# VectorE takes both units of a score pair in one step, and the three engine tables are new: a two-phase vision kernel on one core

## The chip, the cores and the metric

The kernel runs on one core of a Trainium2 chip. The metric is device microseconds of one execution; lower is better. A core has TensorE (PE: matmuls and transposes into PSUM; its weight loads are listed as PEld), VectorE (DVE), ScalarE (ACT), GpSimd (POOL) and a queue that issues transfers (SP). Each engine runs its own list of instructions in order, and they wait for each other by semaphores.

## What is computed

The input is 32 images of 56 x 56 tokens with 32 channels, float32. Two layers follow each other.

```
# window phase, twice (t = 0, 1); t = 1 rolls the image by 3 and masks
h = wmsa(window_partition(layer_norm(x)))   # 7 x 7 windows, 4 heads of 8 channels, softmax
x = x + window_reverse(h)
x = x + ffn(layer_norm(x))                  # 32 -> 128 -> 32, gelu
# linear phase
t = t + linear_attention(ln(t))             # 16 heads of 32, elu features times cos and sin
t = t + mixture(ln(t))                      # 8 experts, the 2 best by a softmax router
```

In `wmsa`, each query's scores over the 49 keys of its window lose their maximum, are exponentiated, transposed and multiplied with the values.

## The kernel before, in words

The tokens of an image are cut into four groups (g) of 14 rows, which lie in the four 32-row strips of the partitions; most tiles are 128 partitions by 392 tokens, one half (j = 0, 1) of each group. PSUM has four banks for the window phase (`wbank`) and four for the linear phase (`lbank`). Image i's window phase runs together with image i - 1's linear phase. The first image's window phase and the last image's linear phase run alone, so 31 stretches are merged.

The work of each phase is a list of steps, 93 for the window phase and 153 for the linear phase. Every engine walks the steps in the same order and issues what it has to do for each. In a merged stretch the tables `AFTER_PE`, `AFTER_ACT` and `AFTER_DVE` say, for each window step, how many linear steps the engine takes behind it; each engine has its own table. They are constants in the source. GpSimd has no linear work.

Window steps, for each t: `center`, `norm`, `scale` (layer norm; ScalarE squares and forms the inverse root, VectorE scales into `xh`), `qk`, `v`, then for each half j eleven `scores` steps u = 0 to 10 and a `tail`, then `proj`, `center`/`norm`/`scale` again, `hidden` and `ffn`. The list begins with `load`, in which TensorE transposes the image and ScalarE copies it into `xw` in two parts; the first window `center` needs both. The linear list begins with `center` and `norm` of the previous image, which read `xl`.

A unit is one group's four windows in one score bank (8 score blocks of 49 keys in 113 partitions); a half has 8 units. TensorE issues the scores of units u and u + 1 together, in step u for even u, into window banks 0 and 1, after both were read for the pair before. VectorE takes for each unit the maximum (`mx`, L1164) and the difference (`pr`, L1166), before in the unit's own step. ScalarE exponentiates unit u in step u + 1 (L956). TensorE transposes it in step u + 2 into window bank 2 ("pt", L692), and ScalarE copies that into `pts` (L959); the next transposes need the copy done. In steps 6 and 10 four units are multiplied with the values (`vbd`), and VectorE normalises the result in step 7 (`normalise`) and in `tail`.

Linear steps: `center`, `norm`, `scale`, `parts` (VectorE splits `lxh` into three bf16 parts, which transfers lay out for TensorE), `turn`, `key` 0 to 29 (a feature matmul, ScalarE's exponential, VectorE's `kf`, and products in odd steps), `state` (ScalarE copies g), and for each half `query` 0 to 17 (exponential, VectorE's `qf` L1245, products in steps 5, 9, 13, 17), `denom`, `rparts`, `spread` 0 to 17 (a broadcast matmul, VectorE's multiply L1255, products; in step 17 VectorE's two `yt` L1260), `mix`; then a second `center`/`norm`/`scale`, `gate` 0 to 5 (the router, on VectorE), `expert` 0 to 9 for each half (VectorE's multiply L1281, products), `out`, `store`. Key and query matmuls rotate over three banks, spread matmuls over two, and a bank is filled again once VectorE is done with it.

Of the kernel before, what the change touches and what calls it, by code (L numbers as in the profile page):

```python
# [16 lines left out]
ALU = mybir.AluOpType  # L17
ACT = mybir.ActivationFunctionType
AX_X = mybir.AxisListType.X
# [9 lines left out]
WTOK = WIN * WIN  # L29
HALF = WIN * SIDE  # L30
WCOLS = SIDE // WIN
HEADS, DH = 4, 8
# [11 lines left out]
PAIRQ = 113  # L44
PAIRS = WCOLS // 2
UNITS = GROUPS * PAIRS // 2
# [173 lines left out]
def linear_fills():  # L220

    f, ring = [], 0
    for s in linear_steps():
# [40 lines left out]
        elif s[0] == "store":  # L264
# [2 lines left out]

AFTER_PE = (4, 1, 0, 1, 0, 2, 1, 0, 0, 3, 2, 2, 2, 1, 1, 2, 1, 0, 3, 1, 4, 2, 0, 3, 0, 2, 1, 3, 0, 0, 2, 2, 2, 4, 1,  # L270
            2, 1, 0, 1, 1, 2, 0, 0, 2, 2, 4, 4, 3, 2, 1, 0, 0, 1, 3, 2, 2, 2, 3, 1, 4, 0, 2, 1, 2, 5, 2, 3, 2, 3, 1,
            1, 2, 0, 2, 0, 0, 3, 1, 0, 2, 0, 0, 0, 1, 1, 3, 5, 3, 9, 3, 0, 0, 0)
AFTER_ACT = (4, 0, 0, 0, 2, 0, 0, 0, 0, 0, 11, 0, 1, 1, 1, 1, 0, 2, 2, 2, 3, 3, 1, 0, 2, 2, 2, 1, 1, 0, 2, 1, 7, 0, 4,
             0, 0, 0, 0, 1, 2, 0, 0, 1, 4, 1, 0, 0, 2, 0, 3, 0, 1, 13, 1, 0, 5, 1, 2, 2, 0, 6, 0, 0, 11, 0, 0, 0, 2,
             0, 3, 1, 2, 0, 2, 0, 0, 0, 1, 2, 5, 0, 0, 8, 1, 1, 1, 3, 4, 5, 0, 0, 0)
AFTER_DVE = (3, 0, 0, 5, 0, 0, 0, 1, 0, 3, 3, 0, 2, 0, 3, 1, 0, 2, 2, 4, 2, 2, 0, 0, 2, 2, 0, 0, 2, 3, 0, 1, 9, 0, 0,
             1, 0, 0, 0, 3, 3, 0, 0, 3, 5, 2, 2, 2, 0, 4, 1, 1, 0, 3, 1, 3, 2, 1, 3, 0, 4, 2, 1, 4, 0, 4, 4, 2, 2, 2,
             2, 1, 1, 0, 2, 1, 1, 0, 1, 0, 1, 1, 1, 2, 1, 1, 6, 1, 2, 11, 0, 0, 0)


def merged_steps(after=AFTER_PE):

# [7 lines left out]
def build(nc, x, weights, consts, out):  # L290
# [4 lines left out]
    with ctx:  # L295
        def sb(name, shape, dt=F32):
            return ctx.enter_context(nc.sbuf_tensor(name, shape, dt))
# [29 lines left out]
        mx = sb("mx", [PAIRQ, 2, 2 * HEADS])  # L327
        pr = sb("pr", [PAIRQ, 4, 2 * HEADS * WTOK])
# [67 lines left out]
        mx_ready, d_ready, p_ready, pts_ready = sem("mx_ready"), sem("d_ready"), sem("p_ready"), sem("pts_ready")  # L396
# [16 lines left out]
        def nth(n, per, k):  # L413

            return n * per + k + 1
# [60 lines left out]
        def w_filled(eng, n, name):  # L476

            bank, k = wplace[name]
            eng.wait_ge(w_full[bank], nth(n, wfills[bank], k))
            return wbank[bank]  # L480
# [114 lines left out]
        def _(pe):  # L595
# [314 lines left out]

            run(pe, window, linear, AFTER_PE)

        @block.scalar
        def _(act):
# [101 lines left out]

            run(act, window, linear, AFTER_ACT)

        @block.gpsimd
        def _(pool):  # L1020
# [23 lines left out]

            run(pool, window, linear, AFTER_PE)

        @block.vector
        def _(dve):
            V = nc.vector
# [11 lines left out]
            for t in range(2):  # L1061
                p = wbank[0][:, 8 * t:8 * t + 8]
# [62 lines left out]
            def window(n, s):  # L1125
                kind = s[0]
                if kind == "scale":
                    _, t, ffn, j = s
                    no = norm_no(t, ffn, j)
                    dve.wait_ge(rstd_ready, nth(n, 8, no))  # L1130
                    bank = wbank[wplace[("xc", t, ffn, j)][0]]
                    dst, src, by = xh[:, j, 0:HALF], bank[:, 0:HALF], rs[:, j, :]
                    if not ffn:
                        dst = single(xh[:, j, :])
                        src, by = (ap.rearrange("p (w q) -> p w q", q=WTOK) for ap in (src, by))
                    V.scalar_tensor_tensor(out=dst, in0=src, scalar=W(f"g{'f' if ffn else 'a'}{t}"), in1=by, op0=ALU.mult, op1=ALU.mult).then_inc(xh_ready, 1)  # L1136
                    if not ffn:

                        dve.wait_ge(xh_ready, nth(n, 8, no))
                        both = xh[:, j, :].rearrange("p (w i q) -> p w i q", i=2, q=WTOK)  # L1140
                        V.tensor_copy(both[:, :, 1, :], both[:, :, 0, :]).then_inc(xdup_ready, 1)
                elif kind == "qk":
                    _, t, j = s
                    bank = w_filled(dve, n, ("k", t, j))
                    V.tensor_scalar(ks[:, j, :], bank[:, 0:HALF], bias[:, t, 1:2], None, ALU.add).then_inc(ks_ready, 1)  # L1145
                elif kind == "v":
                    _, t, j = s
                    for v in range(2):
                        bank = w_filled(dve, n, ("v", t, j, v))
                        pairs = bank[0:2 * WTOK, :].rearrange("p (a b d) -> p a b d", b=2, d=2 * DH)  # L1150
                        for i in range(2):
                            for hp in range(2):
                                last = V.tensor_scalar(vbd[:, j, 16 * v:16 * v + 16, 32 * hp + DH * i:32 * hp + DH * i + DH],  # L1153
                                                       pairs[:, :, hp, DH * i:DH * i + DH],
                                                       C("vmask", 2 * WTOK)[:, i:i + 1], None, ALU.mult)
                        last.then_inc(vbd_ready, 1)
                elif kind == "scores":
                    _, t, j, u = s
                    if u < UNITS:

                        no = (2 * t + j) * UNITS + u
                        bank = w_filled(dve, n, ("s", t, j, u))
                        sc = bank[0:PAIRQ, 0:2 * HEADS * WTOK].rearrange("p (a k) -> p a k", k=WTOK)
                        V.tensor_reduce(mx[:, u % 2, :], sc, AX_X, ALU.max).then_inc(mx_ready, 1)  # L1164
                        dve.wait_ge(mx_ready, nth(n, 4 * UNITS, no))
                        V.tensor_tensor(pr[:, u % 4, :].rearrange("p (a k) -> p a k", k=WTOK), sc,  # L1166
                                        mx[:, u % 2, :].unsqueeze(2).broadcast_to([PAIRQ, 2 * HEADS, WTOK]), ALU.subtract)\
                            .then_inc(d_ready, 1)
                    if u == BATCH_STEPS[0] + 1:
                        normalise(n, t, j, 0)  # L1170
                elif kind == "tail":
                    normalise(n, s[1], s[2], 1)
                elif kind == "proj" or kind == "ffn":
                    _, t, j = s
                    tokens = slice(j * HALF, (j + 1) * HALF)
                    bank = w_filled(dve, n, ("proj" if kind == "proj" else "y", t, j))
                    add = bias[:, t, 3:4] if kind == "proj" else W(f"b2{t}")
                    leaves = kind == "ffn" and t == 1
                    V.scalar_tensor_tensor(out=(xl if leaves else xw)[:, tokens], in0=bank[:, 0:HALF], scalar=add, in1=xw[:, tokens],  # L1179
                                           op0=ALU.add, op1=ALU.add).then_inc(xl_written if leaves else x_updated, 1)  # L1180
# [157 lines left out]

            run(dve, window, linear, AFTER_DVE)

# [136 lines left out]
```

## Time and profile before

| | us |
|---|---|
| median of three runs (6665.19 to 6671.69) | 6669.53 |
| the profiled execution | 6661.23 |
| its span, first to last instruction | 6659.4 |
| mean granted TensorE clock in it | 0.975 |

The clock is a share of TensorE's full 2.4 GHz; 0.5 is its other level, 1.2 GHz. In the timeline a row is a run of like instructions of one engine: start, time to the end of the last, engine, line, operation, out<-in, form and count; the brackets hold the engine's idle time just before and what ended it. L597 is the helper through which all matmuls go. An fp32 matmul is listed as two instructions, a transpose or a bf16 matmul as one.

### The profile page before, as it was taken

The numbers are of one execution on the slowest core, as the hardware profiler recorded it, in microseconds if no ns is written. First come the engines' busy times: TensorE is split into PE (matmuls) and PEld (weight loads), VectorE is DVE, ScalarE is ACT, GpSimd is POOL, SyncE is SP. The second block draws the span as 40 slices with busy tenths as digits, with TensorE's granted clock in tenths as the row PEclk, the third lists the DMA queues.
The fourth block names the chain that finished last, engine by engine and source line by source line (L and its number), as shares of the span: only waits on it lengthen the run. The fifth ranks groups of instructions, "written<-read, shape, count | busy, mean of one in ns | idle before, by whom it ended". The sixth has DMA issues, their size and how long they took to land.

```text
span 6659.4 us, 137396 instructions
## 1 busy us (share of the span) xinstructions
PE 6012.5 (90%) x57524; PEld 3092.4 (46%) x57524; DVE 4612.6 (69%) x9656; ACT 3483.1 (52%) x6721; POOL 411.8 (6%) x164
## 2 busy tenths in 40 slices
PE   5899999998999999999999999999999899999996
PEld 3444444444444444444444444444444444444442
DVE  4577676677776776776776776767767767767775
ACT  2555555555555545555545555455555555555552
POOL 0000000000000000000000000000000000000000
PEclk8899999999999999999999999999999999999998
DMA  1000000000000000000000000000000000000000
GB/s 48 8 23 23 16 14 18 23 23 23 11 13 23 23 23 17 17 13 23 23 23 15 9 23 23 23 21 14 13 23 23 23 16 15 17 23 23 20 11 22
DMA packets 93112, 131.13 MB, mean 20 GB/s; under 512 B 22092, under 2 KB 75468, under 8 KB 91992
## 3 DMA queue, kind: packets, MB, share of 16 engines
q1 hardware_dynamic: 92504, 122.34, 7.4%
q8 instruction: 465, 7.62, 0.5%
q14 instruction: 143, 1.17, 0.1%
HBM read 19.48 MB, written 12.85 MB: 5 GB/s over the span
## 4 chain that ended last, share of the span: by engine, by line
PE 72%; DVE 19%; ACT 5%; issue 2%; DMA 0%; SPq 0%; DVEq 0%; ACTq 0%
PE lbank L597 36%; PE wbank L597 30%; PE wbank L692 6%; DVE pr L1166 2%; DVE mx L1164 2%; DVE qf L1245 2%; DVE vbd L1153 2%; DVE qf L1281 2%; ACT pts L959 1%; ACT xw L934 1%; DVE xl L1179 1%; DVE lrs L1198 1%; DVE lxparts L1202 1%; ACT lrs L984 1%; ACT lrs L986 1%
## 5 line engine op out<-in xcount | busy, mean ns | idle before, releaser
L1255 DVE TENSOR_TENSOR qf<-qf,lbank 128x392 f32<-128x392 f32 x1024 | 537.6, 559 | 403.6 <-PE lbank L597 394.3
L959 ACT ACTIVATE pts<-wbank 98x392 f32<-98x392 f32 x1024 | 508.7, 497 | 476.3 <-PE wbank L692 471.7
L989 ACT ACTIVATE ex<-lbank,cst 112x512 f32<-112x512 f32 x896 | 583.3, 685 | 327.5 <-PE lbank L597 327.4
L1038 POOL TENSOR_TENSOR kbd<-ks,cst 128x1568 f32<-128x1568 f32 x128 | 359.2, 2827 | 5991.0 <-DVE ks L1145 5991.0
L996 ACT ACTIVATE ex<-lbank,cst 128x392 f32<-128x392 f32 x1024 | 558.3, 586 | 322.0 <-PE lbank L597 322.0
L1164 DVE TENSOR_REDUCE mx<-wbank 113x8 f32<-113x392 f32 x1024 | 574.1, 561 | 213.2 <-PE wbank L597 207.3
L1231 DVE SCALAR_TENSOR_TENSOR kf<-ex,lbank 112x512 f32<-112x512 f32 x896 | 578.6, 684 | 197.1 <-ACT ex L989 195.4
L956 ACT ACTIVATE pr<-pr 113x392 f32<-113x392 f32 x1024 | 540.4, 528 | 307.4 <-DVE pr L1166 303.9
L597 PE MATMUL wbank<-xh,wts 128*128 128x392 f32 x1536 | 568.3, 510 | 101.2 <-DVE xh L1136 72.1
L692 PE MATMUL wbank<-cst,pr 113*98 113x113 f32 x4096 | 603.9, 270 | 45.4 <-ACT pts L959 44.6
L1245 DVE SCALAR_TENSOR_TENSOR qf<-ex,lbank 128x392 f32<-128x392 f32 x1024 | 528.1, 559 | 128.1 <-ACT ex L996 123.8
L1166 DVE TENSOR_TENSOR pr<-wbank,mx 113x392 f32<-113x392 f32 x1024 | 580.2, 567 | 35.3
L692 PEld LDWEIGHTS wbank<-cst,pr 113*98 113x98 f32 x4096 | 404.9, 129 | 384.2 <-ACT pts L959 199.9
L597 PE MATMUL wbank<-kbd,qs 32*49 32x196 f32 x8192 | 481.5, 338 | 47.8 <-DVE pr L1166 36.7
L597 PE MATMUL lbank<-lxparts,headsel 128*128 128x392 bf16 x2048 | 453.4, 333 | 55.7 <-DVE lxparts L1215 48.4
L970 ACT ACTIVATE hs<-wbank,bias 128x392 f32<-128x392 f32 x512 | 290.2, 588 | 370.6 <-PE wbank L597 350.2
L597 PE MATMUL lbank<-kf,xs 112*64 112x512 f32 x1792 | 483.3, 618 | 0.7 <-DVE kf L1231 0.7
L597 PEld LDWEIGHTS wbank<-xh,wts 128*128 128x128 f32 x1536 | 284.1, 193 | 329.8 <-DVE xh L1136 101.6
L940 ACT ACTIVATE rs<-wbank 128x392 f32<-128x392 f32 x256 | 123.5, 495 | 523.3 <-PE wbank L597 521.0
L597 PEld LDWEIGHTS wbank<-kbd,qs 32*49 32x49 f32 x8192 | 265.6, 120 | 280.0 <-DVE pr L1166 169.9
L597 PE MATMUL lbank<-qf,ms 128*64 128x392 f32 x2048 | 393.6, 505 | 1.6 <-DVE qf L1255 1.6
L597 PE MATMUL lbank<-xsa,wsa 128*128 128x392 bf16 x1024 | 341.1, 333 | 39.8 <-DVE qf L1245 38.9
(160 smaller groups left out, 9193.1 us busy)
## 6 DMA issues: line engine op xcount, KB each, us to landing
qf<-lxh SPq DMA_DIRECT2D x512, 98.0 KB, 2.2
xsa<-lxparts SPq DMA_DIRECT2D x512, 49.0 KB, 1.9
xin<-x_dram SPq DMA_DIRECT2D x32, 392.0 KB, 4.5
xsb<-lxparts SPq DMA_DIRECT2D x256, 49.0 KB, 1.9
out_dram<-yo SPq DMA_DIRECT2D x32, 392.0 KB, 3.2
qf<-weights_dram SPq DMA_DIRECT2D x1, 1600.0 KB, 6.3
qf<-consts_dram SPq DMA_DIRECT2D x1, 1536.0 KB, 10.6
cst<-consts_dram SPq DMA_DIRECT2D x1, 1434.0 KB, 7.4
```

Of the source, the lines that this page charges most:

```text
L597: return nc.tensor.matmul(dst, lhsT, rhs, start=start, stop=stop)
L692: last = nc.tensor.transpose(bank[0:2 * WTOK, k * 128:k * 128 + PAIRQ], pr[:, (u - 2) % 4, k * 2 * WTOK:(k + 1) * 2 * WTOK], ident[0:PAIRQ ...
L956: nc.scalar.activation(pr[:, (u - 1) % 4, :], pr[:, (u - 1) % 4, :], ACT.Exp).then_inc(p_ready, 1)
L959: nc.scalar.activation(pts[:, (u - 2) % PTS_SLOTS, :, :, :].rearrange("p a b (m q) -> p (a b) m q", m=2), bank[0:2 * WTOK, :].rearrange("p ...
L989: nc.scalar.activation(ex[0:TILE, s[1] % 3, :], bank[0:TILE, :], ACT.Exp, bias=C("minus1", TILE)).then_inc(e_ready, 1)
L996: nc.scalar.activation(ex[:, u % 3, 0:HALF], bank[:, 0:HALF], ACT.Exp, bias=C("minus1")).then_inc(e_ready, 1)
L1038: nc.gpsimd.tensor_tensor(kbd[:, j, :, :, :], ks[:, j, :].rearrange("p (w q) -> p w q", q=WTOK).unsqueeze(2).broadcast_to(wide), C("headma ...
L1164: V.tensor_reduce(mx[:, u % 2, :], sc, AX_X, ALU.max).then_inc(mx_ready, 1)
L1166: V.tensor_tensor(pr[:, u % 4, :].rearrange("p (a k) -> p a k", k=WTOK), sc, mx[:, u % 2, :].unsqueeze(2).broadcast_to([PAIRQ, 2 * HEADS, ...
L1231: V.scalar_tensor_tensor(out=kf[:, k % 4, :], in0=ex[0:TILE, k % 3, :], scalar=1.0, in1=lbank[lplace[("zk", k)][0]][0:TILE, :], op0=ALU.mi ...
L1245: V.scalar_tensor_tensor(out=qf[:, u, :], in0=ex[:, u % 3, 0:HALF], scalar=1.0, in1=lbank[lplace[("zq", j, u)][0]][:, 0:HALF], op0=ALU.min ...
L1255: V.tensor_tensor(qf[:, u, :], qf[:, u, :], bank[:, 0:HALF], ALU.mult).then_inc(qn_ready, 1)
```

## The change

VectorE's part of a `scores` step changes. At an even u it now takes maximum and difference of unit u and then of unit u + 1; at an odd u it takes none. Its normalisation in step 7 stays. All three tables are replaced, with other numbers of linear steps behind each window step; the steps themselves, their order within a phase and all instructions stay.

```diff
-AFTER_PE = (4, 1, 0, 1, 0, 2, 1, 0, 0, 3, 2, 2, 2, 1, 1, 2, 1, 0, 3, 1, 4, 2, 0, 3, 0, 2, 1, 3, 0, 0, 2, 2, 2, 4, 1,
-            2, 1, 0, 1, 1, 2, 0, 0, 2, 2, 4, 4, 3, 2, 1, 0, 0, 1, 3, 2, 2, 2, 3, 1, 4, 0, 2, 1, 2, 5, 2, 3, 2, 3, 1,
-            1, 2, 0, 2, 0, 0, 3, 1, 0, 2, 0, 0, 0, 1, 1, 3, 5, 3, 9, 3, 0, 0, 0)
-AFTER_ACT = (4, 0, 0, 0, 2, 0, 0, 0, 0, 0, 11, 0, 1, 1, 1, 1, 0, 2, 2, 2, 3, 3, 1, 0, 2, 2, 2, 1, 1, 0, 2, 1, 7, 0, 4,
-             0, 0, 0, 0, 1, 2, 0, 0, 1, 4, 1, 0, 0, 2, 0, 3, 0, 1, 13, 1, 0, 5, 1, 2, 2, 0, 6, 0, 0, 11, 0, 0, 0, 2,
-             0, 3, 1, 2, 0, 2, 0, 0, 0, 1, 2, 5, 0, 0, 8, 1, 1, 1, 3, 4, 5, 0, 0, 0)
-AFTER_DVE = (3, 0, 0, 5, 0, 0, 0, 1, 0, 3, 3, 0, 2, 0, 3, 1, 0, 2, 2, 4, 2, 2, 0, 0, 2, 2, 0, 0, 2, 3, 0, 1, 9, 0, 0,
-             1, 0, 0, 0, 3, 3, 0, 0, 3, 5, 2, 2, 2, 0, 4, 1, 1, 0, 3, 1, 3, 2, 1, 3, 0, 4, 2, 1, 4, 0, 4, 4, 2, 2, 2,
-             2, 1, 1, 0, 2, 1, 1, 0, 1, 0, 1, 1, 1, 2, 1, 1, 6, 1, 2, 11, 0, 0, 0)
+AFTER_PE = (0, 4, 0, 0, 0, 5, 0, 0, 0, 3, 0, 5, 1, 1, 0, 2, 2, 0, 1, 1, 2, 0, 2, 1, 2, 1, 1, 2, 0, 2, 1, 2, 2, 0, 2,
+            3, 1, 3, 4, 1, 0, 3, 0, 2, 3, 1, 2, 4, 4, 0, 1, 2, 0, 2, 2, 5, 1, 2, 1, 4, 0, 1, 2, 2, 5, 2, 3, 3, 1, 0,
+            2, 1, 0, 2, 2, 0, 4, 0, 1, 1, 0, 0, 1, 0, 1, 2, 17, 0, 3, 1, 0, 0, 0)
+AFTER_ACT = (2, 3, 0, 0, 3, 0, 0, 1, 1, 0, 1, 7, 0, 1, 0, 3, 0, 1, 0, 3, 1, 0, 0, 3, 1, 2, 2, 0, 1, 1, 3, 0, 0, 3, 2,
+             5, 4, 0, 2, 0, 3, 0, 3, 0, 0, 2, 0, 2, 0, 12, 0, 2, 1, 7, 0, 1, 1, 1, 1, 3, 1, 1, 1, 0, 0, 2, 0, 6, 3, 0,
+             0, 6, 3, 2, 2, 0, 2, 0, 0, 1, 16, 3, 1, 0, 2, 2, 0, 3, 0, 1, 0, 0, 0)
+AFTER_DVE = (1, 0, 5, 1, 1, 0, 0, 1, 0, 3, 3, 0, 2, 2, 0, 3, 0, 1, 6, 0, 0, 0, 0, 0, 2, 2, 1, 0, 2, 3, 4, 1, 1, 0, 1,
+             1, 10, 0, 1, 1, 0, 0, 1, 2, 2, 2, 7, 0, 4, 1, 0, 1, 0, 1, 3, 5, 1, 0, 3, 3, 0, 5, 3, 4, 3, 0, 1, 1, 4, 1,
+             0, 2, 2, 3, 0, 0, 0, 0, 2, 0, 1, 1, 14, 0, 7, 0, 0, 1, 0, 3, 0, 0, 0)
...
-                    if u < UNITS:
-
-                        no = (2 * t + j) * UNITS + u
-                        bank = w_filled(dve, n, ("s", t, j, u))
-                        sc = bank[0:PAIRQ, 0:2 * HEADS * WTOK].rearrange("p (a k) -> p a k", k=WTOK)
-                        V.tensor_reduce(mx[:, u % 2, :], sc, AX_X, ALU.max).then_inc(mx_ready, 1)
...
+                    if u < UNITS and u % 2 == 0:
+                        for k in (u, u + 1):
+                            no = (2 * t + j) * UNITS + k
+                            bank = w_filled(dve, n, ("s", t, j, k))
+                            sc = bank[0:PAIRQ, 0:2 * HEADS * WTOK].rearrange("p (a k) -> p a k", k=WTOK)
+                            V.tensor_reduce(mx[:, k % 2, :], sc, AX_X, ALU.max).then_inc(mx_ready, 1)
+                            dve.wait_ge(mx_ready, nth(n, 4 * UNITS, no))
+                            V.tensor_tensor(pr[:, k % 4, :].rearrange("p (a k) -> p a k", k=WTOK), sc,
+                                            mx[:, k % 2, :].unsqueeze(2).broadcast_to([PAIRQ, 2 * HEADS, WTOK]), ALU.subtract)\
+                                .then_inc(d_ready, 1)
```

## Rows read from the trace of the kernel before

**Rows 1.** The page, busy time, share of the span and instructions of each engine.

```profile
PE 6012.5 (90%) x57524; PEld 3092.4 (46%) x57524; DVE 4612.6 (69%) x9656; ACT 3483.1 (52%) x6721; POOL 411.8 (6%) x164
```

**Rows 2.** Windows, thirty images: length, busy time and count per engine, clock, DMA.

```profile
222.40:6296.00 6073.60, 5579.48 (x53882) 2875.43 (x53881) 4294.51 (x9000) 3262.37 (x6301) 385.88 (x150) 0.98 0.08 19
```

**Rows 3.** Waits of TensorE: us in total, times, longest.

```profile
PE lbank L597 <- DVE qf L1245: 42.5, 72, 1.4
PE wbank L597 <- DVE pr L1166: 36.7, 66, 3.1
...
PE lbank L597 <- DVE lrs L1250: 25.7, 33, 0.8
```

**Rows 4.** Timeline, the start of the image that begins at 3054.83.

```profile
3054.83 0.89 PE L628 MATMUL wbank<-cst,xt 112*128 112x112 f32 x7
...
3055.56 1.50 PE L597 MATMUL lbank<-xl,cst 128*128 128x392 f32 x4
3055.59 1.58 ACT L934 ACTIVATE xw<-wbank 128x448 f32<-128x448 f32 x2 [0.29 <-DVE xl L1179]
...
3057.65 1.55 PE L597 MATMUL lbank<-lrs,cst 128*128 128x392 f32 x4 [0.60 <-ACT lrs L980]
...
3059.04 1.59 PE L597 MATMUL wbank<-xw,cst 128*128 128x392 f32 x4
...
3065.80 2.92 PE L597 MATMUL wbank<-xh,wts 128*128 128x392 f32 x8 [2.18 <-DVE xh L1136]
```

**Rows 5.** Windows, 10 to 20 us into two of 31 images.

```profile
1041.20:1051.20 10.00, 8.99 (x44) 6.37 (x45) 8.76 (x22) 3.02 (x5) 5.60 (x2) 0.83 0.28 67
1244.10:1254.10 10.00, 9.04 (x52) 6.22 (x52) 9.93 (x26) 3.71 (x6) 5.61 (x2) 1.00 0.27 65
```

**Rows 6.** Windows, the same two images from load to load.

```profile
1031.20:1234.10 202.90, 186.32 (x1798) 95.50 (x1797) 143.25 (x300) 108.80 (x211) 12.86 (x5) 0.98 0.08 19
1234.10:1435.60 201.50, 184.57 (x1797) 95.02 (x1796) 143.06 (x300) 108.69 (x211) 12.86 (x5) 0.99 0.08 19
```

**Rows 7.** Groups: busy us, mean ns of one, idle before and its releaser.

```profile
L1166 DVE TENSOR_TENSOR pr<-wbank,mx 113x392 f32<-113x392 f32 x1024 | 580.2, 567 | 35.3
...
L1164 DVE TENSOR_REDUCE mx<-wbank 113x8 f32<-113x392 f32 x1024 | 574.1, 561 | 213.2 <-PE wbank L597 207.3
...
L959 ACT ACTIVATE pts<-wbank 98x392 f32<-98x392 f32 x1024 | 508.7, 497 | 476.3 <-PE wbank L692 471.7
...
L597 PE MATMUL lbank<-wsa,xsa 128*112 128x512 bf16 x896 | 355.7, 397 | 9.1 <-DMA xsb<-lxparts 9.1
```

**Rows 8.** Timeline, the first half's last spread step and mix.

```profile
3160.34 1.23 DVE L1260 TENSOR_TENSOR yt<-lbank,cst 128x392 f32<-128x392 f32 x2 [0.98 <-PE lbank L597]
3160.88 0.93 PE L597 MATMUL wbank<-rs,cst 128*128 128x392 f32 x2
...
3161.71 1.55 PE L597 MATMUL lbank<-yt,cst 128*128 128x392 f32 x4
```

**Rows 9.** Timeline, VectorE's v step and ScalarE's second qs.

```profile
3168.29 0.59 ACT L951 ACTIVATE qs<-wbank,qbias 128x392 f32<-128x392 f32 x1
3168.54 2.16 DVE L1153 TENSOR_SCALAR vbd<-wbank,cst 98x128 f32<-98x128 f32 x8
```

**Rows 10.** Timeline, second spread: VectorE's fifth and sixth multiply.

```profile
3194.16 1.03 DVE L1255 TENSOR_TENSOR qf<-qf,lbank 128x392 f32<-128x392 f32 x2
```

**Rows 11.** Timeline, second pair of the shifted windows; the second half's mix.

```profile
3177.95 0.88 PE L597 MATMUL wbank<-kbd,qs 32*49 32x196 f32 x16 [0.66 <-DVE pr L1166]
...
3207.14 1.55 PE L597 MATMUL lbank<-yt,cst 128*128 128x392 f32 x4 [0.77 <-DVE yt L1260]
```

**Rows 12.** Timeline, the last experts, hidden and store.

```profile
3248.13 2.80 PE L597 MATMUL wbank<-xh,wts 128*128 128x392 f32 x8
3248.16 1.03 DVE L1281 TENSOR_TENSOR qf<-qf,lbank 128x392 f32<-128x392 f32 x2 [0.29 <-PE lbank L597]
...
3252.41 1.03 PE L907 MATMUL lbank<-cst,lxh 128*112 128x128 f32 x7 [0.69 <-DVE lxh L1287]
```

More of the change, by code:

```diff
@@ L1158, in window @@
                     _, t, j, u = s
-                    if u < UNITS:
-                        no = (2 * t + j) * UNITS + u
-                        bank = w_filled(dve, n, ("s", t, j, u))
-                        sc = bank[0:PAIRQ, 0:2 * HEADS * WTOK].rearrange("p (a k) -> p a k", k=WTOK)
-                        V.tensor_reduce(mx[:, u % 2, :], sc, AX_X, ALU.max).then_inc(mx_ready, 1)
[L1165 to L1168, printed above, removed]
+                    if u < UNITS and u % 2 == 0:
[8 more added lines that the diff above has]
+                                .then_inc(d_ready, 1)
                     if u == BATCH_STEPS[0] + 1:
```

## The prediction, written before the change was run

> **What bounds the kernel now.** I read the page first: TensorE is busy for 90% of the span, VectorE for 69%, ScalarE for 52% [rows 1]. The windows by stretch come next. The thirty images from 222.4 to 6296.0 us take 6073.6 us, 202.5 us each, and TensorE works 5579.5 us of it, 186.0 us an image [rows 2]. So 16.5 us an image are waits of TensorE, and its own work hardly moves with the order. Whatever a new order changes is how much of those 16.5 us stands, and whether more is added. The waits say who ends them: mostly VectorE, with its pr, its qf and others [rows 3]. All images repeat one pattern, so one image can be read in the timeline. I take the one that begins at 3054.83.
>
> The reader should see that VectorE and ScalarE are not full, yet set the time: TensorE runs its list in order, and each step wants something from them a few steps later. What counts at each place is whether the work that TensorE has between asking and using is as long as the way round through the other two.
>
> **The edit itself.** Nothing is removed or added: 1024 maxima of 561 ns and 1024 differences of 567 ns remain [rows 7]. A unit costs VectorE 1.13 us, a pair 2.26 us. In the old VectorE table 8 of the 16 pairs of an image already stand together (no linear instruction between the units). The edit therefore joins the other eight, and can save at most the waits of TensorE for pr, 36.7 us in the run or 1.2 us an image [rows 3]. It can cost up to 1.13 us at each joined pair for whatever stands behind it. Tables decide the rest. I laid both orders beside each other and priced each place where the cover gets thinner, per image:
>
> **1. The start of an image: +1.9 us.** The old list goes from the load's transposes straight to four linear steps. The new one has the window's first center there. It needs both of ScalarE's copies into xw, which end at 3055.59 + 1.58 = 3057.17; a hand-over to TensorE takes 0.14 (VectorE's yt end at 3160.34 + 1.23 and are used at 3161.71 [rows 8]). TensorE is free at 3055.56 and would start at 3057.31: a new wait of 1.75 us. The center takes 0.72 and the linear centers 1.4, then come the linear norms: about 3059.6 instead of 3057.65 [rows 4]. From there to the first qk matmul (3065.80) everything is a chain through ScalarE and VectorE, with TensorE already waiting 2.18 us at its end. Nothing in it got shorter, and VectorE still does both parts steps before the window's scale, so the 1.9 us go through whole. Bounds: 1.4 us if the linear norms catch up their old wait of 0.60, 2.2 us if the second window square comes late as well.
>
> **2. Keys: +1.3 us.** Between the transposes of units 5 and 6 of the first half only one key step is left. One pt bank is refilled only after ScalarE's copy: 0.50 plus hand-overs of 0.17, against a key step's two matmuls of 0.4 each, which overlap [rows 7]. That is a wait of 0.3 to 0.4. The state step comes one unit after the last key product and waits about 0.4 for the copy of g; the third pair of the second half waits about 0.35, since VectorE has two keys and the tail in front of its first. Some smaller ones of 0.1 to 0.25 make an estimate of 1.3 in all (0.6 to 2).
>
> **3. Queries of the first half: 0.** They are spread into proj and center, which removes a part of the waits on qf (L1245, 42.5 us in the run, 1.4 an image); I count 0.8. But denom now follows the last product directly and waits for its VectorE multiply; before, a norm stood between them. The second half's denom stands so already, and waits 0.8 (L1250) [rows 3].
>
> **4. First spread and mix: +1.4 us.** The fifth spread step now stands ahead of the hidden matmuls, and its bank hangs on a multiply that VectorE does after the ffn's add: 0.55. In the old order a norm covers VectorE's two yt (3160.34 + 1.23 + 0.14 = 3161.71). In the new one mix follows at once, at 3160.88: a wait of 0.8 [rows 8].
>
> **5. Second qk to v: +1.2 us.** Five query steps now stand between the two v steps. Query 7 needs query 4 done, which on VectorE stands behind eight vbd operations (2.16): 0.55, and query 8 another 0.1. ScalarE has seven exponentials ahead of the second qs copy (0.59), whose bank the second v takes: 0.55 [rows 9].
>
> **6. Second spread: +1.1 us.** Old: one unit (mx and pr, 1.13) stands between the fourth multiply and the fifth, which starts at 3194.16. New: the pair, 2.26. The seventh spread waits for the fifth multiply about 0.8 us, and the multiplies before it come 0.3 later as rparts have moved ahead [rows 10]. Here the pairing itself costs.
>
> **7. Where pairs were awaited already: +0.1 us.** At the second pair of the shifted windows TensorE comes back after about 2.0 us and the pair needs its matmuls (0.8), 2.26 and 0.17: a wait of 1.2 to 1.4, where the old order has 0.66 and, by my reading of the qf waits, 0.4 just before. A wait of 0.9 appears in the next half, and the 0.77 ahead of its mix goes [rows 11].
>
> **8. The end: +0.5 us.** The last expert products move ahead of the hidden matmuls (2.80) that covered them. VectorE's last xg ends at 3248.16 + 1.03, TensorE is free at 3248.13: a wait of 1.2; the wait of 0.7 before the store goes [rows 12].
>
> The sum is 1.9 + 1.3 + 0 + 1.4 + 1.2 + 1.1 + 0.1 + 0.5 = 7.5 us an image.
>
> **The clock.** After the start's waits (2.18 the longest [rows 4]) the granted clock falls in 9 of 31 images, 0.83 in the ten us against 1.00 in the others [rows 5]. An image with the fall took 202.9, the next 201.5 [rows 6]: 1.4 us. With waits of 5.5 us in the same stretch I expect the fall in nearly all images: 22/31 x 1.4 = 1.0 us. It is 0 if the fall stays rare, 3 if it is twice as long and another follows.
>
> Together 8.5 us an image, 31 images with both phases: 263 us. The profiled run took 6661.2 us (span 6659.4), 8 us under the median of the three runs, 6669.5, so 6661 + 263 = 6924; I say 6925.
>
> VectorE is not full and makes TensorE wait: for that, the Trainium skill (Perfetto Trace Analysis, Optimizing Scalar/DVE Operations) advises breaking instructions up so that work completes sooner. The pairing does the opposite, since a query or a spread behind it now completes later. By that rule alone each of the eight joined pairs costs its second unit: 8 x 1.13 = 9.0 us an image, 6940. The rows bear it out only where TensorE comes back before the pair is through (points 6 and 7), which is why my sum goes by places.
>
> **Rivals.**
> *Faster.* Both score banks come free one linear block earlier, and TensorE's waits for pr (1.2 us an image) go; with the queries spread out, the 0.8 us wait on qf goes too. That is 2.0 x 31 = 62 us, 6600. It decides if VectorE finishes a pair before TensorE returns, that is within about 3.2 us of the pair's first matmul. For it: at most pairs several keys stand between. Against it: the start's 1.9 us alone outweigh nearly all, and the second pair of the shifted windows has only 2.0 us. Chance 0.10.
> *Only the start costs.* ScalarE and VectorE lag so far behind TensorE's late start that each later thin cover is met already. Then 1.9 + 1.0 = 2.9 us an image, 90 us, 6750. Against it: most of the later places are short ways round inside a stage, which a late start doesn't lengthen. Chance 0.09.
> *The change does little.* Eight pairs stand together already, and the tables trade waits one for one; 6661 within 13. Chance 0.03. For it: point 3 is such a trade. Against it: the eight points have only one.
>
> **How the numbers follow.** Forecast 0.78, the rivals 0.09, 0.03 and 0.10. Half of the eight sums and no clock gives 3.7 x 31 = 116, 6777; all upper bounds (1.9, 2, 0.5, 2, 1.7, 1.6, 0.5, 0.7 and the clock's 1) give 11.9 x 31 = 369, 7030. The range from 6740 to 7025 takes in the forecast and the small rival, and leaves out 0.13 for the other two and a little of the forecast's upper end. The forecast's own range is 6777 to 7025. A measurement tells 0.2% (13 us) from no change: faster 0.10, same 0.03, slower 0.87.
>
> **What would show it.** TensorE's busy time stays near 186 us an image and its waits grow from 16.5 to some 24. In the timeline of an image the window's first center waits about 1.75 us on xw, the first qk starts some 13 us after the load's first transpose instead of 11, mix waits on yt, the last experts wait on qf. The granted clock falls after the start in most images. Wrong would be: no wait at the first center, or an image under 203 us. The likeliest error is in the many small waits, which I priced one at a time.

## The result and the profile after

| | before | after |
|---|---|---|
| median, us | 6670.61 | 6933.53 |
| spread of its runs | 6665.19 to 6682.0 | 6923.03 to 6945.38 |
| ratio, 95% interval | | 1.0394 (1.0377 to 1.041) |
| span of the profiled execution, us | 6659.4 | 6930.1 |
| mean granted clock in it | 0.975 | 0.955 |

The change costs 263 us. The page's first part, of the changed kernel, beside [rows 1]:

```profile
PE 6139.7 (89%) x57524; PEld 3163.6 (46%) x57524; DVE 4627.7 (67%) x9656; ACT 3467.1 (50%) x6721; POOL 411.7 (6%) x164
```

The counts are the same, and TensorE's own busy time is up by 127 us. The window over thirty images, beside [rows 2], gives it per image:

```profile
223.95:6555.40 6331.45, 5697.42 (x53881) 2939.93 (x53880) 4309.16 (x9000) 3246.89 (x6301) 385.78 (x150) 0.96 0.08 18
```

An image takes 6331.45 / 30 = 211.0 us instead of 202.5. TensorE works 189.9 of it (186.0 before) and waits 21.1 (16.5 before): 4.7 us more waiting and 3.9 us more work with the same instructions. More time for the same instructions points to the clock. With its two levels, full and half, the time at half is 2 x (1 - granted clock) x span: 333 us before, 624 us after. Counted in the same thirty images, the low level stands for 6.4 us an image before and 15.5 after. Half of the 9.1 us more, times the share of 0.9 in which TensorE works, would be 4.1; 3.9 were measured.

TensorE's waits in the whole run, beside [rows 3] (us in total, times, longest):

```profile
PE wbank L597 <- DVE xh L1136: 92.9, 35, 2.8
PE wbank L597 <- DVE pr L1166: 89.2, 98, 3.1
PE lbank L597 <- DVE qf L1281: 77.8, 127, 1.0
...
PE lbank L597 <- DVE lrs L1250: 56.2, 64, 1.0
PE wbank L597 <- ACT xw L934: 47.6, 32, 1.5
PE lbank L597 <- DVE qf L1255: 42.2, 100, 0.8
...
PE lbank L597 <- DVE qf L1245: 21.5, 71, 1.4
...
PE lbank L907 <- DVE lxh L1287: 0.7, 1, 0.7
```

The wait for pr went up from 36.7 to 89.2, that for xw from 1.3 in the run to 47.6, the expert products' qf (L1281) from 41.9 to 77.8, and lrs doubled. Others fell: qf L1245 halved, the store's wait for lxh (L1287) went from 22.1 to 0.7, and the linear norm's 18.5 us on ScalarE's lrs (L980) went altogether. In the timeline, the start of the image that begins at 3176.34, beside [rows 4]:

```profile
3176.34 0.89 PE L628 MATMUL wbank<-cst,xt 112*128 112x112 f32 x7
...
3177.10 1.56 ACT L934 ACTIVATE xw<-wbank 128x448 f32<-128x448 f32 x2 [0.30 <-DVE xl L1179]
...
3178.72 0.98 PE L597 MATMUL wbank<-xw,cst 128*128 128x392 f32 x2 [1.49 <-ACT xw L934]
...
3189.19 1.65 PE L597 MATMUL wbank<-xh,wts 128*128 128x392 f32 x2 [2.84 <-DVE xh L1136]
```

The first window center waits 1.49 us for ScalarE's copies, and the first qk comes 12.85 us after the load's transposes instead of 10.97. Later places in the same image, beside [rows 8 to 12], again by timeline:

```profile
3289.32 1.55 PE L597 MATMUL lbank<-yt,cst 128*128 128x392 f32 x4 [0.76 <-DVE yt L1260]
...
3298.87 0.34 PE L597 MATMUL lbank<-xsa,wsa 128*128 128x392 bf16 x1 [0.30 <-DVE qf L1245]
...
3301.01 1.12 PE L597 MATMUL wbank<-wts,xh 128*98 128x128 f32 x8 [0.28 <-ACT qs L951]
...
3306.49 0.88 PE L597 MATMUL wbank<-kbd,qs 32*49 32x196 f32 x16 [1.31 <-DVE pr L1166]
...
3325.87 0.51 PE L597 MATMUL lbank<-lxparts,headsel 128*128 128x392 bf16 x2 [0.65 <-DVE qf L1255]
...
3377.54 0.87 PE L597 MATMUL lbank<-qf,experts 128*32 128x392 f32 x8 [0.96 <-DVE qf L1281]
```

These are, in order, the first mix on yt, query 7, the second v, the second pair of the shifted windows, the second spread's seventh step and the last expert products. Windows of ten us behind the start and behind that second pair (the columns of [rows 5], the granted clock third from the end):

```profile
3186.34:3196.34 10.00, 7.16 (x23) 4.61 (x23) 7.47 (x17) 1.61 (x3) 4.76 (x2) 0.66 0.23 55
3306.34:3316.34 10.00, 8.81 (x76) 4.25 (x76) 7.74 (x16) 5.59 (x12) 0.00 (x0) 0.83 0.01 2
```

Counted over thirty images in the trace, the low level (1.2 GHz) stands in the first 25 us of an image for 1.0 us before and 4.6 after (in 9 and 22 of the images), from 120 to 145 us for nothing and 3.2 us (in none and 25), and from 165 to 190 us for 5.4 and 7.5.

### The profile page after: what moved, and what is told of

Read it like the earlier page. It is cut to its first block, busy times and chain, and to the rows that moved or that the text cites. A ratio compares the mean times of both kernels' runs of the same rounds, so it can differ in the third digit from the quotient of the medians.

```text
span 6930.1 us, 137396 instructions
## 1 busy us (share of the span) xinstructions
PE 6139.7 (89%) x57524; PEld 3163.6 (46%) x57524; DVE 4627.7 (67%) x9656; ACT 3467.1 (50%) x6721; POOL 411.7 (6%) x164
## 3 DMA queue, kind: packets, MB, share of 16 engines
HBM read 19.48 MB, written 12.85 MB: 5 GB/s over the span
## 4 chain that ended last, share of the span: by engine, by line
PE 71%; DVE 19%; ACT 8%; issue 2%; DMA 0%; SPq 0%; DVEq 0%; ACTq 0%
PE lbank L597 33%; PE wbank L597 30%; PE wbank L692 7%; DVE pr L1166 3%; DVE qf L1281 2%; DVE mx L1164 2%; ACT ex L996 2%; DVE qf L1245 1%; DVE vbd L1153 1%; ACT pts L959 1%; DVE qf L1255 1%; ACT xw L934 1%; DVE kf L1231 1%; DVE xl L1179 1%; ACT lrs L1001 1%
## 5 line engine op out<-in xcount | busy, mean ns | idle before, releaser
L1255 DVE TENSOR_TENSOR qf<-qf,lbank 128x392 f32<-128x392 f32 x1024 | 537.3, 558 | 378.8 <-PE lbank L597 366.0
L597 PE MATMUL wbank<-xh,wts 128*128 128x392 f32 x1536 | 611.4, 542 | 120.6 <-DVE xh L1136 92.9
L1245 DVE SCALAR_TENSOR_TENSOR qf<-ex,lbank 128x392 f32<-128x392 f32 x1024 | 537.3, 559 | 200.3 <-ACT ex L996 198.4
L597 PE MATMUL wbank<-kbd,qs 32*49 32x196 f32 x8192 | 483.9, 340 | 89.2 <-DVE pr L1166 89.2
L597 PEld LDWEIGHTS wbank<-xh,wts 128*128 128x128 f32 x1536 | 306.4, 206 | 372.3 <-DVE xh L1136 130.4
L597 PE MATMUL lbank<-wsa,xsa 128*112 128x512 bf16 x896 | 354.3, 395 | 8.8 <-DMA xsb<-lxparts 8.8
```

The lines of the kernel that those rows point to most:

```text
L597: return nc.tensor.matmul(dst, lhsT, rhs, start=start, stop=stop)
L1245: V.scalar_tensor_tensor(out=qf[:, u, :], in0=ex[:, u % 3, 0:HALF], scalar=1.0, in1=lbank[lplace[("zq", j, u)][0]][:, 0:HALF], op0=ALU.min ...
L1255: V.tensor_tensor(qf[:, u, :], qf[:, u, :], bank[:, 0:HALF], ALU.mult).then_inc(qn_ready, 1)
```

## The experiments

Medians are from runs on the same chip as runs of the kernel before. Period, busy and waits are per image, from the windows over the same thirty images of each profiled execution (length and TensorE's busy time, divided by 30, and their difference). "Low" is the time per image that the granted clock stands at its lower level, counted in the trace over these images.

| kernel | us | ratio to before (95%) | period | busy | waits | low |
|---|---|---|---|---|---|---|
| before | 6668 to 6671 | | 202.5 | 186.0 | 16.5 | 6.4 |
| after | 6933.5 | 1.0394 (1.0377 to 1.041) | 211.0 | 189.9 | 21.1 | 15.5 |
| pairing alone | 6933.1 | 1.0395 (1.0376 to 1.0414) | 210.7 | 190.2 | 20.5 | 15.8 |
| new tables, units mostly single | 7689.8 | 1.1538 (1.1519 to 1.1557) | 235.8 | 202.5 | 33.3 | 43.4 |
| after, old start | 6892.8 | 1.0335 (1.032 to 1.0351) | 209.7 | 190.1 | 19.6 | 15.8 |
| ... and old second qk on two engines | 6920.2 | 1.0378 (1.0363 to 1.0394) | 210.7 | 190.1 | 20.6 | 16.5 |
| ... and on VectorE too | 6815.3 | 1.0218 (1.0201 to 1.0235) | 207.4 | 188.1 | 19.3 | 11.8 |
| nine pairs | 6696.4 | 1.0039 (1.0026 to 1.0052) | 203.2 | 187.3 | 16.0 | 8.5 |
| one pair (yt behind it) | 6768.0 | 1.015 (1.0135 to 1.0165) | 206.0 | 189.0 | 17.1 | 13.9 |
| another pair (keys behind it) | 6743.9 | 1.0113 (1.0098 to 1.0128) | 205.0 | 188.1 | 16.9 | 11.5 |
| joined late | 7033.6 | 1.0546 (1.053 to 1.0562) | 214.0 | 192.3 | 21.8 | 20.7 |
| joined mixed | 6934.9 | 1.0407 (1.0384 to 1.043) | 210.6 | 190.7 | 19.8 | 17.6 |
| before, refilled | 6742.2 | 1.0114 (1.0099 to 1.0129) | 205.0 | 190.0 | 14.9 | 13.9 |
| before, ffn ahead of the store | 6619.6 | 0.9927 (0.9913 to 0.9941) | 200.9 | 186.1 | 14.8 | 7.2 |

In ten of these thirteen runs TensorE's busy time grew by 0.38 to 0.45 us for each us more at the low level, and in the other three it lies less than 1 us beside that. So what the busy column shows is, nearly all of it, the clock.

**The two parts of the change.** My first theory, from the places above, was that the new tables make the loss and the pairing is nearly free.

The pairing alone, on the kernel before:

```diff
-                    if u < UNITS:
+                    if u < UNITS and u % 2 == 0:
+                        for k in (u, u + 1):
...
```

> The pairing alone: VectorE takes both units of a pair in the even unit's step, with the three tables of the kernel before. Theory (the loss sits in the covers that the new tables thin out, and in the low clock behind them; the pairing by itself moves only what VectorE has queued behind an even unit, and the one place where TensorE was seen to wait for that in the changed kernel is spread.1.6, 0.65 us): 0 to 2 us per image, so 6671 to 6735 us, about 6690. Rival (the pairing is what costs, one joined pair in eight or more of an image by about a unit's time each, 9.0 us per image): about 6930 us.

Measured: 6933.1 us, what the whole change costs. The theory fell. TensorE's waits in this run:

```profile
PE lbank L597 <- DVE yt L1260: 58.7, 33, 1.8
PE lbank L597 <- DVE qf L1245: 51.8, 41, 1.5
...
PE lbank L597 <- DVE lrs L1250: 46.3, 33, 1.6
...
PE lbank L597 <- DVE qf L1255: 41.9, 68, 1.1
PE lbank L597 <- DVE kf L1231: 32.5, 32, 1.0
...
PE lbank L597 <- DVE lxh L1188: 19.5, 31, 2.2
...
PE wbank L597 <- DVE pr L1166: 16.2, 35, 3.1
```

The same waits in the kernel before, beside [rows 3]:

```profile
PE lbank L597 <- DVE yt L1260: 25.4, 33, 0.8
...
PE lbank L597 <- DVE qf L1255: 8.6, 37, 0.8
...
PE lbank L597 <- DVE lxh L1188: 2.2, 1, 2.2
...
PE lbank L597 <- DVE kf L1231: 0.7, 1, 0.7
```

yt, qf L1245, lrs, qf L1255, kf and lxh are up by 146 us together, pr is down by 21 us. The balance, 125 us or 4.0 us for each of 31 images, is as large as the whole rise in waits (20.5 - 16.5); smaller waits that rose and fell cancel. All six are linear work, none of it the pair's own. The timeline ahead of the second mix shows one of them:

```profile
3325.18 0.57 DVE L1164 TENSOR_REDUCE mx<-wbank 113x8 f32<-113x392 f32 x1
...
3325.78 0.57 DVE L1166 TENSOR_TENSOR pr<-wbank,mx 113x392 f32<-113x392 f32 x1
...
3326.26 0.56 DVE L1164 TENSOR_REDUCE mx<-wbank 113x8 f32<-113x392 f32 x1
...
3326.85 0.57 DVE L1166 TENSOR_TENSOR pr<-wbank,mx 113x392 f32<-113x392 f32 x1
3327.33 1.03 DVE L1260 TENSOR_TENSOR yt<-lbank,cst 128x392 f32<-128x392 f32 x2
...
3328.51 1.55 PE L597 MATMUL lbank<-yt,cst 128*128 128x392 f32 x4 [1.84 <-DVE yt L1260]
```

The second unit's mx and pr stand ahead of yt, and mix waits 1.84 us where it waited 0.77 [rows 11]: 1.07 more, the time from 3326.26 to 3327.33. It is as late as the second unit is long.

The new tables with single units:

```diff
-                    if u < UNITS and u % 2 == 0:
-                        for k in (u, u + 1):
+                    if u < UNITS and ((t, j, u - u % 2) in SPLIT or u % 2 == 0):
+                        for k in ((u,) if (t, j, u - u % 2) in SPLIT else (u, u + 1)):
```

> The new tables, with the old order on VectorE (each unit's maximum and difference in its own step) in 11 of the 12 pairs in which the two orders differ; the pair of units 4 and 5 of the second image half's first part stays joined. Theory: the loss stays but for the 0.65 us that TensorE waits at spread.1.6, so 0 to 1 us per image less than the changed kernel, 6900 to 6935 us, about 6912. Rival (the pairing costs): the loss goes with 11 of its 12 places, 6680 to 6720 us.

Measured: 7689.8 us, far off both. (SPLIT splits ten of the eleven pairs between which the new VectorE table puts linear instructions, and not 11 of 12: a half has no units 8 and 9. The eleventh stays joined.) In these tables a pair's units must stand together: apart, the second unit comes late and TensorE waits for the banks that it frees. The wait for pr, 89.2 in the changed kernel, became

```profile
PE wbank L600 <- DVE pr L1169: 443.6, 283, 3.5
```

So the change has no part that carries the loss by itself. The pairing alone costs 264 us on the old tables. On the new ones, joining those ten pairs saves some 756 us (7689.8 against 6933.5), and both together cost 263. Which of the changed kernel's longer waits go with which part is seen by comparing this run: those for xw (47.6), the experts' qf (75.7) and xh (92.6) stand here as well, so the tables make them; those for lrs (27.0 instead of 56.2) and the spread's qf (24.0 instead of 42.2) are lower with single units. The new tables do cover what waited in the pairing alone: yt (25.1), kf (0.7) and lxh (2.2) stand in the changed kernel as before.

**What makes a pair dear.** Of the sixteen pairs, seven already stand together in VectorE's old order; nine have linear instructions of VectorE between. Here each pair is joined or not by a list (EARLY: both units in the even step, LATE: both in the odd step), on the old tables:

```diff
+    if pair in EARLY:
+        return (u, u + 1) if u % 2 == 0 else ()
+    if pair in LATE:
+        return (u - 1, u) if u % 2 else ()
+    return (u,)
...
-                    if u < UNITS:
...
+                    for k in units_at(t, j, u):
```

> Tables of the kernel before, nine of the sixteen pairs joined: all but the seven behind whose first unit VectorE has linear steps that TensorE soon asks for (units 2 and 3 of the second part of the first half; 0 and 1, 4 and 5, 6 and 7 of the first part of the second half; 0 and 1, 2 and 3, 6 and 7 of its second part), which stay single. New theory, from the run of the pairing alone (a joined pair costs by the linear steps that it pushes behind its second unit, 1.13 us late, and only where TensorE has no cover for them; the joining itself costs nothing): 0 to 0.8 us per image, 6670 to 6695 us. Rival (each joined pair costs alike, 262 us over sixteen): about 6815 us.

Measured: 6696.4, 28 us over before, just past the theory's 6695. The rival was counted too high, since only three of these nine pairs change the order; three of nine at 264 us would be 88. These three joined pairs are cheap: TensorE's waits even fell by 0.5 us an image, and its busy time rose by 1.3.

One pair alone, EARLY = ((1, 1, 0),), the one with yt behind it:

> Tables of the kernel before, one pair joined: units 0 and 1 of the second part of the second half, behind whose first unit the yt of the last spread is queued, which the second mix waits for. New theory: the wait ahead of the second mix goes from 0.77 to about 1.84 us as in the run of the pairing alone, and if the low clock around the second proj there (about 1.7 us more than before) is that wait's doing it comes too: 1.1 to 2.8 us per image, 6703 to 6757 us. Rival (one joined pair in sixteen costs a sixteenth): 16 us, about 6686 us.

Measured: 6768.0, 100 us, a little more than the theory's upper end. The wait at mix is 1.84 again. Of the 3.6 us by which the period grew, 3.0 are TensorE's busy time; the low level stands 7.5 us longer.

Another single pair, EARLY = ((0, 1, 2),), run later:

> Tables of the kernel before, one pair joined, another than in the run of one pair: units 2 and 3 of the second part of the first half, behind whose first unit key.26 and key.27 are queued. Theory (the wait alone has the same price at both places, about 1.05 us, and what made the other pair cost 3.1 us per image is that low clock followed there and does not here): the wait at key.29 appears with 1.0 us, no low clock behind it, 1.0 to 1.6 us per image, 6700 to 6720 us. Rival (a joined pair with linear steps behind it costs about 3 us anywhere): 6760 us.

Measured: 6743.9, 75 us, between the two. The wait at the key product came as forecast, 58 to 60 us into the image:

```profile
3154.83 1.08 PE L614 MATMUL lbank<-kf,xs 112*64 112x512 f32 x4 [1.03 <-DVE kf L1247]
```

"No low clock behind it" was wrong: not near it, but more than 100 us on, in a stretch whose instructions and waits are those of before. Windows from 167 to 187 us into an image (granted clock third from the end), two of the kernel before, then two of this one, then two of the pair with yt:

```profile
2816.48:2836.48 20.00, 16.46 (x156) 10.26 (x155) 14.76 (x38) 7.55 (x16) 0.00 (x0) 0.83 0.35 83
3020.00:3040.00 20.00, 16.37 (x154) 9.87 (x155) 15.49 (x38) 6.10 (x12) 0.00 (x0) 0.83 0.30 71
```

```profile
3056.46:3076.46 20.00, 16.99 (x139) 11.79 (x138) 12.81 (x33) 5.33 (x13) 0.00 (x0) 0.66 0.33 76
3262.02:3282.02 20.00, 16.81 (x170) 11.54 (x162) 14.68 (x38) 7.30 (x17) 0.00 (x0) 0.83 0.35 82
```

```profile
3064.87:3084.87 20.00, 16.99 (x140) 11.95 (x139) 12.65 (x33) 5.33 (x13) 0.00 (x0) 0.66 0.33 77
3270.59:3290.59 20.00, 17.35 (x157) 12.97 (x157) 12.25 (x33) 5.42 (x14) 0.00 (x0) 0.66 0.35 82
```

Single images differ: such a window has 0.66 in 1 of thirty images before, in 9 with the key pair and in 21 with the yt pair. Over thirty images the low level stands from 165 to 190 us for 5.4 us before, 9.0 with the key pair and 11.6 with the yt pair. The router's waits in this stretch fell from 0.6 us an image to 0.1 and 0.15, so that all waits together grew by 0.4 and 0.6 only.

The other four pairs that change the order were not joined singly.

All pairs LATE, so that the linear steps come ahead of the first unit:

> Tables of the kernel before, all sixteen pairs joined in the odd unit's step, so that the linear steps between the two units come ahead of the first unit, and it is the first unit's maximum and difference that are late. New theory: the linear steps are on time and the waits of the pairing alone at key.29, denom.1, spread.1.2, mix.1 and gate.0 (4 us with the ones between) go, but a unit late by 0.6 to 2.5 us makes the transposes two steps later wait where four or two linear steps stand between (units 4 and 6 of the first part of the second half): 2 to 5 us per image, 6735 to 6825 us. Rival (two units in a row on VectorE cost whichever side they are put on): 6900 us or more.

Measured: 7033.6, past the rival's bound. The added waits at denom and mix went (lrs 25.8 and yt 25.1, as before), and others came: the first unit is now the late one. TensorE's waits in this run:

```profile
PE wbank L614 <- DVE pr L1182: 150.7, 191, 3.1
...
PE lbank L614 <- DVE kf L1247: 41.8, 32, 1.3
```

pr here is the pr of before at another line number: 150.7 us against 36.7. So in these tables both sides of a pair have little cover.

Five LATE, the others EARLY:

> Tables of the kernel before, all sixteen pairs joined, five of them (units 2 and 3 of the second part of the first half, 0 and 1 of the first part of the second half, 0 and 1, 2 and 3, 6 and 7 of its second part) in the odd unit's step, where one or two short linear steps stand between and the first unit has room, the others in the even one's. New theory: of the 8.2 us of the pairing alone there remain the waits at denom.1 (0.67) and spread.1.2 (1.07) and a part of the low clock: 2 to 4 us per image, 6735 to 6795 us. Rival (two units in a row cost on either side): 6900 us or more.

Measured: 6934.9, on the rival's side: 8.1 us an image over before instead of 2 to 4, 3.4 of it waits and 4.8 TensorE's busy time. Trading one late item for the other left the sum where it was.

**The changed kernel's own places.** Old start:

```diff
-AFTER_PE = (0, 4, 0, 0, 0, 5, 0,
+AFTER_PE = (4, 1, 0, 1, 0, 2, 1,
...
-AFTER_ACT = (2, 3,
+AFTER_ACT = (4, 1,
```

> The changed kernel with TensorE's and ScalarE's first entries as before: TensorE takes four steps after the load, one after the first center and so on to nine at the seventh window step, and ScalarE four after the load and one after the first center; VectorE's table is left. Theory: the 1.9 us by which the first qk starts later goes, and the low clock behind it (about 1.6 us in the first qk and v) with it, 3.4 us per image, about 6825 us (6800 to 6860). Rival 1 (the late start costs only its 1.9 us, and the low clock comes from elsewhere): about 6872 us. Rival 2 (a late start is taken up by later slack of TensorE): under 1 us per image, 6900 us or more.

Measured: 6892.8, 41 us less, between the two rivals. The first qk is back at 10.97 us and the waits fell by 1.5 us an image, but the period by only 1.3: the low clock did not go. It stands behind the start in 29 of thirty images, behind the same waits (0.60, 0.67, 2.18) after which the kernel before has it in 9; the end of the image ahead of it is another one than before.

Old start, and the second qk and v as before on TensorE and ScalarE:

```diff
-AFTER_PE entries 53 to 57 (from 0): 2, 2, 5, 1, 2
+AFTER_PE entries 53 to 57: 3, 2, 2, 2, 3
-AFTER_ACT entries 53 to 57: 7, 0, 1, 1, 1
+AFTER_ACT entries 53 to 57: 3, 1, 0, 5, 1
```

> As the run with the old start, and the five entries of TensorE and ScalarE at the second qk, the second v and the first scores of the second part laid as before. Theory: the waits at query.1.7 and v.1.1 go (0.3 us each), the one of 1.31 us ahead of the third scores falls to what it was (0.66), and with it the low clock behind it (1.2 us): 2.0 to 2.4 us per image less than the run with the old start, about 6755 us where that one is at 6825. Rival (the wait ahead of the third scores comes from VectorE's order, which is left): 0.6 us per image less at most, about 20 us under the run with the old start.

Measured: 6920.2, 27 us more, where theory and rival both had it faster. The waits at query 7 and the second v went, and in the image at 3174.68 these stand behind:

```profile
3300.47 0.34 PE L597 MATMUL lbank<-xsa,wsa 128*128 128x392 bf16 x1 [1.13 <-DVE qf L1245]
...
3302.71 1.55 PE L597 MATMUL wbank<-kbd,qs 32*49 32x196 f32 x16 [1.73 <-DVE pr L1166]
```

VectorE, left in its order, held the second v's eviction behind two queries. With its entries 55 and 56 laid so too (5, 1 to 3, 3):

> The run with old start and second qk laid as before, with VectorE's entries there as well: it takes the second v's eviction ahead of queries 7 and 8 of the second half instead of behind them. Theory (VectorE's order was what made that run 27 us slower: it held the second v, which TensorE had been given earlier, behind two queries that it had been given later, and so the joined pair of the first scores, whose second unit's end the third scores' banks wait for): the first pair is 1.2 us earlier, the waits at query.1.12 and scores.1.0.2 (1.13 and 1.73 us) fall to 1.7 us together, 1.2 us per image less than that run and 0.2 to 0.6 less than the run with the old start, 6870 to 6885 us, and less if the low clock behind goes too. Rival (the joined pair's own length makes that wait, wherever the pair begins): within 15 us of the run with second qk laid as before, 6905 to 6935 us.

Measured: 6815.3, 105 us less than the run before it and well under the theory's 6870. The wait at query 12 is gone, and that of the pair is

```profile
3255.68 0.88 PE L597 MATMUL wbank<-kbd,qs 32*49 32x196 f32 x16 [1.39 <-DVE pr L1166]
```

1.39 for both, where the theory had 1.7. The waits give 1.3 us of the 3.3 by which the period fell, TensorE's busy time 2.0. Here a table moved on two of three engines was worse by 27 us than one not moved. Why the low level fell with it, from 16.5 to 11.8 us an image, is not shown.

**A faster kernel.** The waits shown in the kernel before suggested three moves in TensorE's table:

```diff
-AFTER_PE entries (from 0) 31, 32: 2, 2; 43, 44: 2, 2; 89, 90: 3, 0
+AFTER_PE entries 31, 32: 1, 3; 43, 44: 0, 4; 89, 90: 2, 1
```

> The kernel before, pairing and VectorE's and ScalarE's tables untouched, with three moves in TensorE's table that put a ready step ahead of a waiting one: the transposes of the first half's second part's step 9 ahead of query.0.5 (which waits 0.81 us), the first ffn ahead of spread.0.0 (1.32 us), and the second last ffn ahead of the store (0.69 us), which also lets VectorE free the bank that hidden.1.1 waits 0.84 us for. Theory (each of these waits is a bare cover that a ready step of 0.6 to 0.9 us fills): 0.6 and 0.6 and 1.5 us, 2.7 us per image less than before, about 6586 us (6560 to 6640). Rival (the waits are only moved to the next step that asks for the same chain): 6660 us or more.

Measured: 6742.2, slower than before by 74 us. Two moves met steps that weren't ready:

```profile
3159.51 0.60 PE L692 MATMUL wbank<-cst,pr 113*98 113x113 f32 x4 [1.45 <-ACT pts L959]
...
3175.80 1.28 ACT L970 ACT_TABLE_LOAD   x1
...
3177.83 2.19 PE L597 MATMUL wbank<-hs,wts 128*32 128x392 f32 x8 [0.78 <-ACT hs L970]
```

The ffn waits 0.78 and then for each of ScalarE's four copies (2.19 us instead of 0.9), which start late behind a table load of 1.28 us. So these two moves gained nothing, but they are not the loss: all of TensorE's waits fell by 1.5 us an image, and its busy time rose by 4.0, some 1.3 of it the longer ffn row. The rest is the low level, 13.9 us an image instead of 6.4, which stands longer from 165 to 190 us (11.7 instead of 5.4), some 80 us or more behind these two moves. Why it does is not shown. The third move alone:

> The kernel before with the third move of the refilled kernel alone: the second last ffn stands ahead of the store in TensorE's order. Theory (in the refilled kernel the lead over before went from 4.2 us late to 2.5 us late at this place, so the move took 1.7 us off, and the other two moves put waits of 1.45 and 2.1 us in the place of 0.81 and 1.32): 1.5 to 1.7 us per image, about 6618 us, faster than both kernels. Rival (the low clock, which stood longer in the last part of an image in every kernel whose order was touched, takes it back): 6660 us or more.

Measured: 6619.6 us, ratio 0.9927 (0.9913 to 0.9941), faster than both kernels and within 2 us of the theory. The end of an image, beside [rows 12]:

```profile
3231.45 0.88 PE L597 MATMUL lbank<-qf,experts 128*32 128x392 f32 x8
3232.14 0.90 PE L597 MATMUL wbank<-hs,wts 128*32 128x392 f32 x8
...
3233.01 1.03 PE L907 MATMUL lbank<-cst,lxh 128*112 128x128 f32 x7
...
3233.87 2.85 PE L597 MATMUL wbank<-xh,wts 128*128 128x392 f32 x8
```

The ffn is ready and covers the store's 0.69; VectorE frees its bank earlier, and the hidden matmuls behind the store lose their wait of 0.84. TensorE's waits fell by 1.6 us an image, its busy time stayed, and the rival's low clock did not come (5.5 us from 165 to 190 us, 5.4 before).

## Why the prediction was right in its sum and not in its terms

6925 was forecast and 6933.5 measured, 8.5 us an image against 8.6. Two terms were wrong in size, one by 2.8 us too much and one by 2.9 too little; that they made up for each other is luck. What the sum was ascribed to did not hold either.

**The waits were too dear.** 7.5 us an image forecast, 4.7 measured; they grew from 16.5 to 21.1 and not to "some 24". By points (TensorE's idle time per image over thirty images, after less before):
- Point 1, start, 1.9 forecast: 1.6, and with 0.3 of longer work the first qk came 1.88 us later; the center's wait was 1.49 where 1.75 was forecast.
- Point 2, keys, 1.3: 0.5. State's wait is 0.27 where 0.4 was forecast, and the second half's third pair doesn't wait.
- Point 3, queries, 0: 0.2; denom's 0.78 came as forecast, and the gain on qf L1245 was 0.7 (0.8 forecast).
- Point 4, 1.4: 1.0; mix 0.76 (0.8 forecast), spread 0.43 (0.55).
- Point 5, 1.2: 0.4; 0.30 at query 7 and 0.28 at v, 0.55 forecast for each.
- Point 6, 1.1: 0.9; the seventh spread waits 0.65 (0.8 forecast).
- Point 7, 0.1: 0.2; the second pair waits 1.31, inside the 1.2 to 1.4 forecast, and the 0.9 in the next half came.
- Point 8, 0.5: 0.3; the last experts wait 0.96 (1.2 forecast).

The router's waits, which no point has, fell by 0.5; with them and waits under 0.1 us the points add to the 4.7 but for rounding. Points 2 and 5 were mis-sized most, by 0.8 each.

**The clock was too cheap.** 1.0 us forecast, 3.9 measured as TensorE's longer busy time, where the prediction looked for "near 186 us" and held that this work "hardly moves with the order". The fall at the start became the rule as forecast (22 of thirty images, 9 before), but lasted longer: the granted clock is 0.66 in the ten us where 0.83 was assumed [rows 5]. A second one behind the pair of the shifted windows, and a longer one at the second proj, stood at most in the bound ("3 if it is twice as long and another follows"). That bound is not in the range: what is called all upper bounds takes 1 for the clock and 1.9 for the start, where the points have 3 and 2.2. With these the sum is 14.2 us, 7101 and not 7030.

**Whose the loss is.** "Tables decide the rest" and "here the pairing itself costs" at point 6 alone were wrong: the pairing by itself costs as much as the change, by waits at other places. I had looked for the late items only in the new order. The count of eight joined pairs was also off by one; nine have linear instructions of VectorE between their units.

The Trainium skill (Perfetto Trace Analysis, Optimizing Scalar/DVE Operations) advises breaking instructions up where VectorE isn't saturated and causes bubbles elsewhere, and by it alone the prediction counted 9.0 us an image, 6940. For the pairing alone the runs agree with it, 8.2 us an image. The price per pair that the prediction made of it does not hold here: three pairs whose order changed cost 28 us together, one other pair 100.

**The rivals.** "Faster" wanted TensorE's waits for pr to go. With the pairing alone they did shrink, from 36.7 to 16.2 us, and lost to the 146 us that waits for linear work gained; in the changed kernel they rose to 89.2. "Only the start costs" and "the change does little" did not come: with the old start back, 222 of the 263 us stayed.

**What stays open.** Why the low clock stands where it does. With the key pair and in the refilled kernel, the stretch around the second proj had the instructions of before and, but for the router's, its waits, and a longer low level. No run here separates what decides it; so the clock's part of each run's time is measured, not explained.

## What to carry to other kernels

When two operations are put together on an engine, list what stands behind the second one, and ask for each item when its consumer comes and what covers it; here that decided between 28 us for three pairs and 100 us for one. Don't expect the parts of an order that was tuned as a whole to add up: here single units in the new tables cost 1021 us, and a move on two of three engines 27. Move a single step ahead of a wait only where that step is certainly ready. Where the bounding engine's clock can fall, a new wait can cost more than its length: for the two single pairs two and a half to three and a half times. A wait taken away at the end of the image gave back just its length, 1.6 us.

## What was unexpected of the hardware

A wait of 1.07 us more cost 3.6 us an image in one place and one of 1.03 us cost 2.6 in another; 3.0 and 2.1 us of these are TensorE's longer busy time, with 7.5 and 5.1 us more at the lower of its two clock levels; 3.6 of the 5.1 stand a hundred us behind the second wait. Behind one and the same series of waits at the start (0.60, 0.67, 2.18 us), the clock fell in 9 of thirty images in the kernel before, in 22 with the key pair and in 29 with the old start.

The Trainium skill (TensorE: Matmul & The Clock Gate, Part 1: The HAM clock gate) says that the clock gate's window runs freely and doesn't begin with the kernel, so that the moment at which the clock rises depends on where in it the first matmul lands. The same for a fall in the middle would fit the runs whose stretches differ only in when they come; none of them shows the window itself.
